# BitNet stage of a two-layer kernel: order of ScalarE's copies, bank rotation, scale chain, and place of GpSimd's key and value parts

**Profiler page.** How to read it: one execution, slowest core, us unless ns; L and a number is a source line. 1 busy time by engine, 2 the same in 40 slices (tenths; PEclk the granted TensorE clock), 3 DMA queues, 4 the chain that set the end, 5 groups by cost and what they waited for, 6 DMA issues and landing times.

```text
span 562.8 us, 9680 instructions
## 1 busy us (share of the span) xinstructions
PE 537.2 (95%) x3250; PEld 460.8 (82%) x3250; DVE 385.1 (68%) x815; ACT 355.4 (63%) x741; POOL 323.9 (58%) x325
## 2 busy tenths in 40 slices
PE   8999997998989999999999999999999989899997
PEld 6778765776778988998999999999999868677886
DVE  4858993699856576655655576636765857878883
ACT  4652245675678777766756565736766655787882
POOL 2679255899358697755645324425787465762320
PEclk9999998999999999999999999989999989999999
DMA  8911144610158677877577666524454745346751
GB/s 268 378 54 54 59 151 120 198 39 1 43 177 235 206 208 237 277 227 225 198 238 233 197 205 202 188 78 150 153 185 137 252 118 152 114 144 191 224 175 39
DMA packets 66544, 94.73 MB, mean 168 GB/s; under 512 B 6336, under 2 KB 38976, under 8 KB 66496
## 3 DMA queue, kind: packets, MB, share of 16 engines
q1 hardware_dynamic: 66496, 94.12, 52.6%
HBM read 66.71 MB, written 27.39 MB: 167 GB/s over the span
## 4 chain that ended last, share of the span: by engine, by line
PE 66%; DVE 17%; ACT 5%; issue 5%; POOL 4%; DMA 2%; SPq 0%; DVEq 0%; ACTq 0%; POOLq 0%
PE ps L1622 20%; PE ps L1623 19%; PE ps L1624 19%; PE ps L1754 4%; DVE xr L1230 2%; PE ps L1861 2%; DVE st L1135 1%; DMA xr<-in_x 1%; PE ps L1845 1%; DVE h L1165 1%; DMA cw_row<-cw_scratch 1%; DVE inner L1294 1%; DVE am L1434 1%; DVE e_lo L1547 1%; DVE e_r L1537 1%
## 5 line engine op out<-in xcount | busy, mean ns | idle before, releaser
L674 POOL TENSOR_TENSOR probs<-probs,rsum 128x512 f32<-128x512 f32 x64 | 66.6, 1044 | 57.6 <-DVE rsum L1318 57.5
L1313 DVE TENSOR_REDUCE nmax<-ps 128x2 f32<-128x512 f32 x64 | 44.0, 687 | 33.5 <-PE ps L1624 33.1
L1011 ACT ACTIVATE probs<-ps,nmax 128x256 f32<-128x256 f32 x128 | 59.9, 481 | 1.7 <-DVE nmax L1313 1.6
L1097 ACT ACTIVATE e_hi<-e_r 128x512 fp32r<-128x512 f32 x64 | 40.3, 629 | 31.0 <-DVE e_r L1537 30.0
L592 POOL TENSOR_TENSOR kv_w_lo<-blk_raw,kv_w_hi 128x1024 fp32r<-128x1024 f32 x16 | 38.8, 2424 | 36.2 <-ACT kv_w_hi L843 27.6
L1537 DVE SCALAR_TENSOR_TENSOR e_r<-ps,cw_row 128x512 f32<-128x512 f32 x64 | 43.6, 684 | 14.2 <-PE ps L1624 12.0
L1304 DVE TENSOR_TENSOR pT_lo<-ps,pT_hi 128x512 fp32r<-128x512 f32 x64 | 43.8, 685 | 12.8 <-ACT pT_hi L1017 12.2
L797 POOL TENSOR_TENSOR e_lo<-e_sq,e_hi 128x512 fp32r<-128x512 f32 x19 | 24.6, 1296 | 44.2 <-ACT e_sq L1103 39.3
L1309 DVE TENSOR_TENSOR oT_lo<-ps,oT_hi 128x512 fp32r<-128x512 f32 x32 | 22.1, 692 | 39.8 <-ACT oT_hi L1021 39.8
L1017 ACT ACTIVATE pT_hi<-ps 128x512 fp32r<-128x512 f32 x64 | 38.3, 601 | 15.8 <-PE ps L1754 15.6
L598 POOL TENSOR_TENSOR k_hl<-k_hl 128x512 fp32r<-128x512 f32 x20 | 26.0, 1298 | 37.1 <-ACT k_hl L938 37.0
(11 more groups left out here) (311 smaller groups left out, 1873.6 us busy)
## 6 DMA issues: line engine op xcount, KB each, us to landing
cw_row<-cw_scratch SPq DMA_DIRECT2D x64, 256.0 KB, 3.4
v_hl<-v_scratch SPq DMA_DIRECT2D x24, 512.0 KB, 3.6
blk_raw<-in_w_blocks SPq DMA_DIRECT2D x22, 512.0 KB, 4.5
k_scratch<-kv_out SPq DMA_DIRECT2D x32, 256.0 KB, 2.6
v_scratch<-kv_out SPq DMA_DIRECT2D x32, 256.0 KB, 3.2
v_scratch<-kv_hi SPq DMA_DIRECT2D x24, 256.0 KB, 2.5
k_hl<-k_scratch SPq DMA_DIRECT2D x12, 512.0 KB, 3.5
k_hl<-k_scratch SPq DMA_DIRECT2D x20, 256.0 KB, 4.6
```

The costliest lines, as they stand in the source:

```text
L674: nc.gpsimd.tensor_tensor(probs[:, b, :, :], probs[:, b, :, :], rsum[:, b, :].unsqueeze(2).to_broadcast([P, 2, S]), ALU.mult).then_inc(pro ...
L1011: last = nc.scalar.activation(probs[:, b, t, :], ps[:, S_BANK[b], t * S:(t + 1) * S], ACT.Exp, bias=nmax[:, b, t:t + 1], accum_out=esum[:, ...
L1097: nc.scalar.activation(e_hi[i % 4][:, :], e_r[i % 2][:, :], ACT.Square).then_inc(e_hi_done, 1)
L1313: V.tensor_reduce(nmax[:, b, :], ps[:, S_BANK[b], :].rearrange("p (t k) -> p t k", t=2), AX.X, ALU.max, negate=True).then_inc(max_done, 1)
```

**Starting point.**

| what | value |
| --- | --- |
| time, median of 3 (lowest to highest) | 564.43 us (561.67 to 565.45) |
| profiled execution, its time and its span | 564.64 us, 562.8 us |
| PE busy | 537.2 us (95%) |
| VectorE (DVE) busy | 385.1 us (68%) |
| ScalarE (ACT) busy | 355.4 us (63%) |
| GpSimd (POOL) busy | 323.9 us (58%) |
| one k_hl split on GpSimd (L598), mean | 1298 ns |
| one block's low part on GpSimd (L592), mean | 2424 ns |
| share of PE in the chain that ended last | 66% |

**Reference program.**

```python
def act_quant(x):                       # per token
    scale = 128 / clip(max(abs(x)), 1e-5)
    return clip(round(x * scale), -128, 127) / scale
def weight_quant(w):                    # one scale per matrix, values -1, 0, 1
    scale = 1 / clip(mean(abs(w)), 1e-5)
    return clip(round(w * scale), -1, 1) / scale
gate = act_quant(x) @ weight_quant(w_gate).T        # 256 -> 1024
up   = act_quant(x) @ weight_quant(w_up).T
y    = act_quant(fwht(silu(gate) * up)) @ weight_quant(w_down).T   # 1024 -> 256
x = x + tanh(g_ffn[0]) * y
```

**Modification.** FILLS moves the two units of "u0" to "g1". BLOCKS loads the key block ("K", 3) and the value block ("V", 2) ahead of ("Q", 0). Bank pair 0 enters the rotation at the third place instead of the first. On ScalarE the rounding of the second half's tokens (second_tokens) stands behind the copies of u1's units, behind the first tile's fT_hi, and behind one unit of f0. On VectorE the first tile's low part (turned_low) moves ahead of the second half's scales, and the reciprocal of a tile's maximum is taken straight from the maximum, so that three operations instead of four lie ahead of s2_ready. On GpSimd key_low(0) and value_low(0) stand behind the last tile and a wait for it, and a block's low part is made at tiles 0, 2 and 5 instead of 0, 2 and 3. The high part of block 8 moves ahead into the loop's end.

```diff
@@ -134,6 +134,7 @@
         am_c = sb("am_c", [P, NT], F32, region)
         c_gate = sb("c_gate", [P, NT], F32, region)
         c_up = sb("c_up", [P, NT], F32, region)
+        c_most = sb("c_most", [P, NT], F32, region)
         qtok = sb("qtok", [P, GN, D], F32, region)
         qT = sb("qT", [P, NG, DC, GT], BF16, region)
         am2 = sb("am2", [P, 2, 4], F32, region)
@@ -307,7 +308,7 @@
         Y0_PAIR = [6, 0, 2, 6, 0, 2, 6, 0]
         UP_BANK = [2, 3, 4, 5]
 
-        BLOCKS = [("K", 0), ("V", 0), ("K", 1), ("V", 1), ("K", 2), ("Q", 0), ("K", 3), ("V", 2), ("O", 0), ("Q", 1), ("V", 3),
+        BLOCKS = [("K", 0), ("V", 0), ("K", 1), ("V", 1), ("K", 2), ("K", 3), ("V", 2), ("Q", 0), ("O", 0), ("Q", 1), ("V", 3),
                   ("V", 0), ("O", 1), ("K", 1), ("Q", 2), ("O", 2), ("V", 1), ("K", 2), ("Q", 3), ("V", 2), ("O", 3),
                   ("K", 3), ("V", 3), ("S", 0), ("D", 0)] + [("E", q) for q in range(E // 4)]
         STEP_OF_BLOCK = {0: 10, 1: 11, 2: 12, 3: 13, 4: 14, 5: 15, 6: 16, 7: 17, 8: 18, 10: 19, 11: 20, 12: 21, 14: 22,
@@ -345,7 +346,7 @@
                 UNITS += [(kind, quad, n, g, j) for g in halves for n in range(4)]
                 SLOT_ENDS[j] = len(UNITS)
         NF = len(UNITS)
-        FILLS = {"s0": 4, "s1": 2, "a11": 1, "y2": 1, "y6": 4, "u0": 2, "g1": 1, "u1": 3, "f0": 3, "g2": 1, "f1": 2, "d4": 1, "d5": 1, "c6": 1, "d6": 1}
+        FILLS = {"s0": 4, "s1": 2, "a11": 1, "y2": 1, "y6": 4, "g1": 3, "u1": 3, "f0": 3, "g2": 1, "f1": 2, "d4": 1, "d5": 1, "c6": 1, "d6": 1}
         FRONT_UNITS = sum(FILLS.values())
         slots = [at + str(u) for u in range(NU) for at in "me" if at + str(u) not in TASK_IN_STEP]
         for key in slots[:NF - FRONT_UNITS]:
@@ -403,7 +404,7 @@
         free = [4, 2, 6]
         for u in FFN:
             if u == ("W", "f1"):
-                free.insert(0, 0)
+                free.insert(2, 0)
             elif u == ("W", "d4"):
                 free.remove(0)
             elif u[0] not in "DWP":
@@ -505,7 +506,6 @@
             load_block(3)
             store("y6")
             load_block(4)
-            store("u0")
             load_block(5)
             store("g1")
             store("u1")
@@ -656,16 +656,17 @@
                 nc.gpsimd.tensor_tensor(d[:, :, 1], f[:, :, 0], f[:, :, 1], ALU.subtract).then_inc(fly_done, 1)
                 if n == 0:
                     block_low(4)
-                elif n in (2, 3):
-                    block_low(3 + n)
+                elif n == 2:
+                    block_low(5)
                 elif n == 5:
-                    key_low(0)
-                elif n == 6:
-                    value_low(0)
+                    block_low(6)
 
             pool.wait_ge(h_ready, NG + 1)
             block_low(7)
+            pool.wait_ge(q2_clipped, NT)
+            key_low(0)
             key_low(1)
+            value_low(0)
             block_low(8)
             block_low(9)
 
@@ -923,14 +924,11 @@
 
             def second_tokens():
 
-                take_unit(FILL_AT["u1"][0])
                 act.wait_ge(q1_scaled, 1)
                 act.wait_ge(q1_ready, 1)
                 for n in range(GN, NT):
                     last = nc.scalar.activation(qtok[:, n - GN, :], h[:, n, :], ACT.Copy, scale=am_r[:, n:n + 1], bias=ROUND)
                 last.then_inc(q1_rounded, 1)
-                for k in FILL_AT["u1"][1:]:
-                    take_unit(k)
 
             def key_high(u):
                 if u < NU and is_raw(u, "K"):
@@ -954,10 +952,7 @@
                     nc.scalar.activation(inner[:, i % 2, :], ps[:, b:b + 2, :], ACT.Silu, scale=c_gate[:, i:i + 1])\
                         .then_inc(silu_done, 1)
                     take("g" + str(i))
-                    if i == 1:
-                        second_tokens()
-                    else:
-                        take("u" + str(i))
+                    take("u" + str(i))
                 if i == 1:
                     block_high(4)
                 if i == GN - 1:
@@ -968,12 +963,17 @@
                         act.wait_ge(q2T_filled, 2 * (i - 3) + half + 1)
                         nc.scalar.activation(q2T[:, 4 * half:4 * half + 4, :].rearrange("p c t -> p (c t)"), ps[:, b + half, :], ACT.Copy)\
                             .then_inc(q2T_done, 1)
+                if i == NT + 1:
+                    block_high(8)
                 if 0 <= i - 1 < NT:
                     act.wait_ge(fT_filled, i)
                     b = pair_of["F", i - 1]
                     nc.scalar.activation(fT_hi[:, :, :], ps[:, b:b + 2, :], ACT.Copy).then_inc(fT_hi_done, 1)
                 if i == 1:
-                    take("f0")
+                    take_unit(FILL_AT["f0"][0])
+                    second_tokens()
+                    for k in FILL_AT["f0"][1:]:
+                        take_unit(k)
                 if 0 <= i - 2 < NT:
                     act.wait_ge(s2_ready, i - 1)
                     if i > 2:
@@ -1002,7 +1002,6 @@
                     take("d6")
             query_high(0)
             query_high(1)
-            block_high(8)
             block_high(9)
 
             def exponent(u, b):
@@ -1263,10 +1262,14 @@
                 dve.wait_ge(z_hi_done, g + 1)
                 V.tensor_tensor(z_lo[:, g, :, :], a_sel[:, g, :, :], z_hi[:, g, :, :].bitcast(F32), ALU.subtract).then_inc(z_done, 1)
 
+            def token_maxima(g):
+
+                s = slice(g * GN, (g + 1) * GN)
+                return V.tensor_reduce(am[:, s], h[:, s, :], AX.X, ALU.max, apply_absolute_value=True)
+
             def token_scales(g):
 
                 s = slice(g * GN, (g + 1) * GN)
-                own(V.tensor_reduce(am[:, s], h[:, s, :], AX.X, ALU.max, apply_absolute_value=True))
                 own(V.tensor_scalar(am_c[:, s], am[:, s], Q_EPS, 1.0 / 128.0, ALU.max, ALU.mult))
                 return V.reciprocal(am_r[:, s], am_c[:, s])
 
@@ -1276,6 +1279,7 @@
                 if g:
                     dve.wait_ge(q1_rounded, 1)
                 else:
+                    own(token_maxima(0))
                     own(token_scales(0))
                     for n in range(GN):
                         last = V.tensor_scalar(qtok[:, n, :], h[:, n, :], am_r[:, n:n + 1], ROUND, ALU.mult, ALU.add)
@@ -1283,7 +1287,8 @@
                 if g:
                     dve.wait_ge(q1T_filled, g)
                 V.tensor_scalar(q1[:, :, :], qtok[:, :, :], ROUND, 127.0, ALU.subtract, ALU.min).then_inc(q1_ready, 1)
-                V.tensor_scalar(c_up[:, s], am_c[:, s], wmean[:, 1:2], None, ALU.mult)
+                own(V.tensor_scalar(c_up[:, s], am_c[:, s], wmean[:, 1:2], None, ALU.mult))
+                V.tensor_scalar(c_most[:, s], c_up[:, s], 128.0, 1.0 / Q_EPS, ALU.mult, ALU.mult)
                 V.tensor_scalar(c_gate[:, s], am_c[:, s], wmean[:, 0:1], None, ALU.mult).then_inc(scales_ready, 1)
 
             def inner_values(i):
@@ -1293,6 +1298,13 @@
                 dve.wait_ge(up_values_filled, i + 1)
                 V.tensor_tensor(inner[:, i % 2, :], inner[:, i % 2, :], ps[:, b:b + 2, :].rearrange("p a n -> p (a n)"),
                                 ALU.mult).then_inc(inner_done, 1)
+
+            def turned_low(n):
+
+                b = pair_of["F", n]
+                dve.wait_ge(fT_hi_done, n + 1)
+                V.tensor_tensor(fT_lo[:, :, :].rearrange("p c t -> p (c t)"), ps[:, b:b + 2, :].rearrange("p a n -> p (a n)"),
+                                fT_hi[:, :, :].rearrange("p c t -> p (c t)").bitcast(F32), ALU.subtract).then_inc(fT_done, 1)
 
             def query_low(u):
                 dve.wait_ge(q_hi_done, u + 1)
@@ -1424,6 +1436,9 @@
                 if 0 < i < NT:
                     inner_values(i)
                 if i == 1:
+                    last = token_maxima(1)
+                    turned_low(0)
+                    own(last)
                     token_scales(1).then_inc(q1_scaled, 1)
                     quantise(1)
                 if 0 <= i - 2 < NT:
@@ -1432,18 +1447,14 @@
                     b, a = pair_of["H", n], am2[:, n % 2, :]
                     dve.wait_ge(had_filled, n + 1)
                     own(V.tensor_reduce(a[:, 0:1], ps[:, b:b + 2, :], AX.XY, ALU.max, apply_absolute_value=True))
+                    own(V.reciprocal(a[:, 2:3], a[:, 0:1]))
+                    V.tensor_scalar(a[:, 2:3], a[:, 2:3], 128.0, c_most[:, n:n + 1], ALU.mult, ALU.min).then_inc(s2_ready, 1)
                     own(V.tensor_scalar(a[:, 1:2], a[:, 0:1], c_up[:, n:n + 1], Q_EPS, ALU.mult, ALU.max))
-                    own(V.reciprocal(a[:, 0:1], a[:, 1:2]))
-                    V.tensor_scalar(a[:, 2:3], a[:, 0:1], 128.0, c_up[:, n:n + 1], ALU.mult, ALU.mult).then_inc(s2_ready, 1)
                     V.tensor_scalar(a[:, 3:4], a[:, 1:2], fdown[:, 0:1], None, ALU.mult)
                 if i == NT:
                     newton(0, GN, 1)
-                if 0 <= i - 1 < NT:
-                    n = i - 1
-                    b = pair_of["F", n]
```

(10 more changed lines are left out.)

**Forecast.** It saw almost no engine slack from 115 to 135 us, a loose place from 85 to 95 us, and attention as PE's. Gains of 2 + 0.8 + 0.7 = 3.5 us gave 561.0 us, range 557.0 to 565.0 us.

**Outcome.** The kernel now needs 1.7% less time.

The kernel after took 554.43 us (median of 4, 553.97 to 555.35) against 564.51 us before (median of 4, 561.67 to 565.45): ratio 0.9829, 95% interval 0.9806 to 0.9853. The change gains 10.1 us, nearly three times what was forecast. The profiled spans are 552.2 and 562.8 us. Busy times hardly moved (VectorE 385.4 against 385.1 us, ScalarE 354.2 against 355.4 us, GpSimd 323.4 against 323.9 us), so work was not removed there. PE is busy 533.4 us against 537.2 us with the same 3250 matmuls recorded: some of them ran at the lower clock before. What went is waiting time and slow-clock time.

The account below looks back on a forecast made before the run.

Parts of the forecast that it names:

- PE's 3.1 us wait for ScalarE's copies: From 85 to 95 us: ScalarE copies the units freeing PE's banks before its rounding, so the wait shrinks by about 2 us.
- half of the slow matmuls' loss: Behind that wait, some eight matmuls of 0.43 instead of 0.23 us lose 1.6 us; half, 0.8 us, was to go.
- 0.7 us for the whole loop: Tile loop: earlier scale and less GpSimd work, limited by PE's slack of 0.47 + 0.78 us from 115 to 135 us.
- relief for GpSimd: Tile loop: the rotation and two GpSimd splits leaving the loop relieve GpSimd; counted within the loop's 0.7 us.
- GpSimd's splits: They land behind the last tile, before attention's first scores; counted 0 there. Leaving the loop was part of its 0.7 us.
- The scale chain: Tile loop: scale ready one small VectorE step sooner, the same number of VectorE operations; within the loop's 0.7 us.
- The way to the other side: VectorE waits for a later rounding, its idle time moving into the busy loop; splits delay first scores: 568 us, no separate chance.

**Why the prediction was right or wrong.**

The prediction was 561.0 us with a range of 557.0 to 565.0 us, and a chance of 0.22 for a gain of over 1%; 554.43 us, 1.7% faster, lies below the range. It had the direction and one of two places, and sized that place too small. The largest miss is the other place, for which it gave 0.7 us.

**Main cause: the order at tile 1, which removes a wait of PE and the slow clock behind it.** The prediction said that PE's 3.1 us wait for ScalarE's copies would shrink by 2 us and half of the slow matmuls' loss, 0.8 us, would go: 2.8 us. The mechanism was right and the size was off. Putting only this order into the kernel before gained 4.5 us (ratio 0.992, 0.9888 to 0.9951), and taking only it out of the kernel after cost 5.4 us, of 10.1 us in all. In the changed kernel the whole wait is gone, except 0.5 us for a block's low part, because the rounding now stands behind the copies and waits 1.3 us for its scales with nothing of PE's held up. All of the slow stretch is gone too, not half: the granted clock was 0.83 from 90 to 100 us before, 10 x 0.17 = 1.7 us, and 1.00 after. In all three profiled kernels that kept the old order PE stood for 3.1 to 4.0 us and then ran at the lower of its two clocks (1.2 of 2.4 GHz); in all five with the new order neither happened there. The sum is 3.1 - 0.5 + 1.7 = 4.3 us, beside the 4.5 us measured; in the profile the first tile's lead is 3.8 us. To halve a clock term was a hedge: here the slow stretch went as a whole with the wait ahead of it. The Trainium skill, in "TensorE: Matmul & The Clock Gate", Terms, puts the cost of a throttled stretch at its time multiplied by the share of clock pulses withheld; by that rule, half of the slow stretch is lost, and the trace agrees: in it a matmul starts every 0.43 us where every 0.23 us is usual.

**A rival for that place fell, taken alone.** GpSimd stood idle for 9.3 us there, until ScalarE had made the high part of weight block 4, and the second tile's Hadamard steps came behind that block. With only this high part moved ahead, GpSimd began early and the kernel gained 1.0 us, within its uncertainty of none. But the high part belongs to the order that gained 4.5 us: by an estimate from the traces, PE would have waited some 3.5 us for the low part if only the copies had moved. That was not run, so how the 4.5 us divide between the two stays open.

**Failed step: 0.7 us for the whole loop.** The prediction read PE's slack from 115 to 135 us, found 0.47 + 0.78 us, and took it for the loop's. The loop has a second loose place outside that window: from 130 to 140 us PE was busy 7.63 of 10 us before, and 9.08 after. There and near 105 us stand two waits of the kernel before, of 1.98 and 0.73 us, that the bank rotation decides; both are gone in the kernel after. With the rotation put back alone the kernel lost 3.5 us (ratio 0.9891, 0.9859 to 0.9922), as PE waited 1.98 us for VectorE's down sum before it could fill a bank again, and 0.73 us ahead of the second half's transposes. The prediction spoke of the rotation as relief for GpSimd; it is a matter of which earlier user a bank still has.

**Left out: the slow clock outside tile 1.** The prediction priced one slow stretch. By the mean granted clock of the timed runs, 5.4 us of clock were withheld before (14 runs) and 1.2 us after (4 runs), so some 4 of the 10.1 us are clock, and the stretch at tile 1 is 1.7 us of them. With only the order changed in the kernel before it was 3.1 us. With the order, the rotation and GpSimd's list each taken back out of the kernel after, it was 4.1, 2.9 and 3.1 us. So about half or more of what each of these parts is worth came as granted clock. In the profile before, two of the three slow stretches lie far behind the loop, in code that the change leaves alone.

**GpSimd's splits: counted 0 behind the loop, where nothing is seen of them, and next to nothing within it, which was too little.** From the last tile's down sum to attention's first pT_hi it is 7.34 us with the splits behind the loop and 7.36 us with them inside. Putting GpSimd's list back cost 2.7 us by the medians (ratio 0.9876, 0.9849 to 0.9903), though its interval overlaps the change's. About 1.0 us of it is a later last tile; the rest is a low-clock stretch in that profile.

**The scale chain: worth nothing measurable, as argued.** With it put back the ratio was 0.9827 against 0.9829: the same operations remain on VectorE.

**The way to the other side did not come about.** VectorE's wait for the rounding is 1.78 us after and was 1.77 us before.

The parts taken back singly add up to 5.4 + 3.5 + 2.7 - 0.1 = 11.5 us, where 10.1 us was gained. Each ratio's interval reaches 1.3 us or more to either side, so this sum neither shows nor excludes a small effect of the parts that were not tried alone (the u0 units moved to g1, the blocks' order, the high part of block 8, the loosened wait of the first transposes of attention).

**What stays open.** Of the 10.6 us between the two profiled spans, 7.7 us are there when attention begins and 8.1 us when the products with gw_hi begin (367.87 us before, 359.76 us after). The last 2.5 us come later, in code that the change leaves alone. The kernel before has two further low-clock stretches there, 370 to 375 and 455 to 460 us, each at 0.66 of the clock and so 1.7 us. This window is one, with PE busy all of it.

```profile
370.00:375.00 5.00, 5.00 (x25) 4.48 (x25) 1.38 (x2) 1.92 (x7) 0.00 (x0) 0.66 0.05 16
```

The same work after, 8 to 10 us sooner, ran at 1.00:

```profile
362.00:367.00 5.00, 5.00 (x35) 4.59 (x35) 2.48 (x4) 2.94 (x9) 0.00 (x0) 1.00 0.10 16
```

No run ties these stretches to a part of the change, and the timed runs give only a run's mean clock, not where it fell. Why the kernel after has fewer of them is not shown.

**What to carry to other kernels.**

Price an in-order engine's queue by what waits behind an operation that itself waits: ScalarE's rounding, waiting 3.7 us for its scales, cost PE 3.1 us and then 1.7 us of slow clock, and moving copies and a weight block's high part ahead of it gave 4.5 us with no work removed. Read the slack of a pipelined loop over its whole length, ends included, since the middle was full here while waits of 0.7 and 2.0 us lay nearer its ends. When banks rotate, list for each use who used the bank last and when that engine lets it go; one index in a list was worth 3.5 us. Compare the mean granted clock of the timed runs as well as their times: here some 4 of 10.1 us were clock.

**What the hardware showed that was not expected.**

VectorE's smallest operations here took up to seven times their usual length. In the kernel before, these act on four elements per partition, and the first ones ran while GpSimd was in the first tile's passes (until 81.8 us):

```profile
78.01 1.20 DVE L1146 TENSOR_SCALAR ln_i<-ln_v 128x4 int32<-128x4 int32 x1
79.25 0.17 DVE L1147 TENSOR_SCALAR ln_y<-ln_i 128x4 int32<-128x4 int32 x1
79.45 1.14 DVE L1153 SCALAR_TENSOR_TENSOR ln_t<-ln_y 128x4 f32<-128x4 f32 x1
80.63 1.19 DVE L1154 TENSOR_TENSOR ln_t<-ln_t,ln_v 128x4 f32<-128x4 f32 x1
81.85 0.16 DVE L1155 SCALAR_TENSOR_TENSOR ln_y<-ln_t,ln_y 128x4 f32<-128x4 f32 x1
82.05 0.16 DVE L1153 SCALAR_TENSOR_TENSOR ln_t<-ln_y 128x4 f32<-128x4 f32 x1
82.24 0.16 DVE L1154 TENSOR_TENSOR ln_t<-ln_t,ln_v 128x4 f32<-128x4 f32 x1
```

GpSimd's passes beside them:

```profile
77.91 1.27 POOL L651 TENSOR_TENSOR fly<-inner 128x512 f32<-128x512 f32 x1
79.26 1.30 POOL L655 TENSOR_TENSOR inner<-fly 128x512 f32<-128x512 f32 x1
80.53 1.26 POOL L656 TENSOR_TENSOR inner<-fly 128x512 f32<-128x512 f32 x1
```

The same happens to the new c_most after, and to c_up, which moved under tile 1's GpSimd passes (1.26 us, against 0.22 us before with GpSimd idle):

```profile
91.90 1.26 DVE L1290 TENSOR_SCALAR c_up<-am_c,wmean 128x4 f32<-128x4 f32 x1
93.20 1.20 DVE L1291 TENSOR_SCALAR c_most<-c_up 128x4 f32<-128x4 f32 x1
94.31 0.22 DVE L1292 TENSOR_SCALAR c_gate<-am_c,wmean 128x4 f32<-128x4 f32 x1
```

Each of the five long ones starts inside a GpSimd pass and ends 0.03 us after that pass does. The same two lines, L1153 and L1154, take 0.16 us each from 82.05 us on, when GpSimd stands idle. The Trainium skill, "SBUF — State Buffer", section "SBUF: two separate sides", says that VectorE and GpSimd share a pair of ports under an exclusive lock, and that the one that comes second waits for the other's whole instruction, if the VectorE operation is in a mode that uses two ports or has two inputs in SBUF while the GpSimd operation reads SBUF. The rows fit that, though they do not show the mode of an operation. No run here took GpSimd's work away to prove it.
